# Diagonal blocks by four DMAs a slot and a reordered opening, in a recommender tower on one core

## The chip, the core and the metric

The kernel runs on 1 core of one Trainium2 chip. The metric is the time of an execution in device microseconds, as the median of several runs.

## What is computed

From 24 tables of rows of 16 numbers, 2048 samples of 24 ids pick their embeddings. Three layers of feature crossing follow, each weighting all pairs of a field of the embeddings and a row of the layer before, then a small dense tower with two ReLU layers.

```python
e = jnp.stack([tbl_0[ids[:, 0]], ..., tbl_23[ids[:, 23]]], axis=1)   # 2048 x 24 x 16
Xk = e
for W in (W0, W1, W2):                                               # 64 rows each
    Wr = W.reshape(24, Xk.shape[1], 64)
    Xk = jnp.einsum('bfd,bhd,fho->bod', e, Xk, Wr)
    outs.append(Xk.sum(axis=2))
h = jnp.concatenate(outs + [dense_ctx], axis=1)                      # 2048 x 208
h = jnp.maximum(h @ W_top1 + b_top1, 0.0)
h = jnp.maximum(h @ W_top2 + b_top2, 0.0)
y = h @ W_top3
```

## The kernel before

The 2048 samples are 16 tiles of 128. A tile is gathered, split into a rounded part and a rest, turned by TensorE, and makes 2 slots of 64 samples, 32 slots in all. A slot is 1024 columns (sample x position), as two halves of 512 on the two halves of the partitions. All engines run lists of instructions written out by hand, with semaphores between them; the order within a slot is that of the function `slot(q)` of each engine.

- GpSimd: `gather(t)`, 24 indirect DMAs a tile (L212).
- ScalarE and VectorE: `split_hi` (L231) and `split_lo` (L472) of a tile; PE `turn` (L569), 8 transposes into the PSUM pair called misc; ScalarE `copy_turned` (L240), 8 copies into x0p.
- Layer 1 of slot p: PE `add_pairs` three times (L586), ScalarE `square` (L250), PE `layer1` in three thirds (L593), ScalarE `copy_x1` (L260). It is done two slots ahead (p = q + 2), inside slot q; slots 2 and 4, which turn a tile that is needed at once, do it late.
- SP: `load_x1w(p)`, 8 DMAs (L194) that copy x1 into x1w, each row eight times; it is needed from slot p on.
- Layer 2 of slot q, 12 steps: PE `spread_x0` three times (L578) into ring0 and ring1 by turns, VectorE `product` (L483, 6 buffers), PE `contract` (L603, 4 instructions a step). VectorE also sums x1 (L488).
- Layer 3 of the slot before: ScalarE `copy_x2` (L267), PE `turn_x2` (L618), ScalarE `copy_x2t` (L274), PE `gram_of` (L628) with x2t against `diag`, blocks that hold the embeddings of 4 samples on diagonals; ScalarE `copy_gram` (L293); PE `sum_group` (L639) every fourth slot.
- The diagonals: in every slot PE `collect_x0t` (L610, 4 matmuls of 48 columns) brings x0 back with samples on the partitions into misc, and ScalarE `diagonals` (L282, 4 activations, each scaled by a column of `own_row`) writes them into `diag`.
- The dense tower (L648 to L665, at the end L673 to L691) follows every eight slots.

Before slot 0 come constants, the gathers of tile 0, four matmuls on weights that warm PE up (L833), the turn of tile 0 and layer 1 of slots 0 and 1. Layer 1 of slot 2 stands at the end of slot 0, that of slot 3 in slot 1.

## Time and profile before

| | |
|---|---|
| median of 3 runs | 724.4 us (723.88 to 725.9) |
| profiled execution | 724.22 us, of which the span of the profile is 722.4 us |
| TensorE matmul | busy 676.9 us (94%) |
| VectorE | busy 498.1 us (69%) |
| ScalarE | busy 339.6 us (47%) |
| GpSimd | busy 364.1 us (50%) |
| mean granted TensorE clock | 0.988 |

The busy share is of the span. A queue's or an engine's idle time costs only where another waits for it, so the chain of waits and the timelines are read beside it. Ends of matmuls are modelled: two rows of PE can overlap by a few hundredths, and the distance from start to start is the sounder length.

### The profile page before, as it was taken

How to read it: one execution, taken by the hardware profiler on the slowest of the kernel's cores; microseconds unless marked ns; L12 is line 12 of the kernel's file. 1: busy time of each engine (PE TensorE's matmuls, PEld its weight loads, DVE VectorE, ACT ScalarE, POOL GpSimd, SP SyncE). 2: the span in 40 equal slices, each digit the busy share in tenths (PEclk: the TensorE clock that was granted, in tenths of full speed). 3: DMA queues.
4: the chain of work that ended last, by engine and by line, in shares of the span. 5: the costliest groups of instructions: out<-in, count | busy, mean ns of one | idle time of the engine just before them, and what ended most of it. 6: DMA issues, size and time to landing. Idle time of an engine off the chain costs nothing.

```text
span 722.4 us, 11794 instructions
## 1 busy us (share of the span) xinstructions
PE 676.9 (94%) x4689; PEld 276.4 (38%) x4689; DVE 498.1 (69%) x476; ACT 339.6 (47%) x628; POOL 364.1 (50%) x388
## 2 busy tenths in 40 slices
PE   1378998989999999999999999999999999999998
PEld 0112343334334334343344433344333433344356
DVE  4006786868888668587888568487888569487950
ACT  1051545446555544545555554445555454444243
POOL 6777777777777774726666562726656000000000
PEclk9987999999999999999999999999999999999999
DMA  9028565636666636266666636366656626255500
GB/s 154 7 32 188 95 135 87 135 76 124 124 125 124 124 74 130 48 120 122 123 122 124 122 61 130 59 122 122 123 122 123 117 47 125 64 117 118 118 1 1
DMA packets 58116, 73.73 MB, mean 102 GB/s; under 512 B 18278, under 2 KB 25070, under 8 KB 58046
## 3 DMA queue, kind: packets, MB, share of 16 engines
q1 hardware_dynamic: 45773, 69.82, 48.7%
q0 software_dynamic: 12288, 3.17, 3.8%
q8 instruction: 37, 0.61, 0.3%
q14 instruction: 18, 0.14, 0.1%
HBM read 5.83 MB, written 0.01 MB: 8 GB/s over the span
## 4 chain that ended last, share of the span: by engine, by line
PE 91%; POOL 3%; ACT 2%; DMA 1%; issue 1%; SPq 0%; DVE 0%; ACTq 0%; DVEq 0%
PE acc L603 48%; PE acc L593 11%; PE ring L578 6%; PE misc L628 4%; PE ring L586 3%; PE misc L639 3%; PE ring L657 3%; POOL emb L212 3%; PE misc L618 3%; PE misc L569 2%; PE misc L610 2%; PE ring L648 2%; PE ring L649 1%; ACT x0p L240 1%; PE ring L683 1%
## 5 line engine op out<-in xcount | busy, mean ns | idle before, releaser
L483 DVE TENSOR_TENSOR prod<-ring,x1w 128x1024 f32<-128x1024 f32 x384 | 443.3, 1216 | 142.8 <-PE ring L578 132.7
L212 POOL DMA_INDIRECT emb<-in_table,idx x384 | 363.9, 948 | 193.3 <-issue 114.4
L603 PE MATMUL acc<-prod,w 128*64 128x512 f32 x1536 | 371.4, 607 | 4.4 <-DVE prod L483 2.2
L250 ACT ACTIVATE squares<-ring 120x1024 f32<-120x1024 f32 x94 | 96.0, 1025 | 196.3 <-PE ring L586 196.3
L603 PEld LDWEIGHTS acc<-prod,w 128*64 128x64 f32 x1536 | 97.5, 137 | 191.2 <-issue 133.9
L593 PE MATMUL acc<-squares,w 120*64 120x512 f32 x384 | 100.9, 613 | 1.3 <-ACT squares L250 1.2
L293 ACT ACTIVATE gram<-misc 128x400 f32<-128x400 f32 x64 | 53.5, 896 | 7.2 <-PE misc L628 7.2
L240 ACT ACTIVATE x0p<-misc 48x256 fp32r<-48x256 f32 x128 | 48.5, 379 | 15.7 <-PE misc L569 14.4
L578 PE MATMUL ring<-x0p,wide 48*128 48x512 f32 x192 | 48.3, 500 | 0.0
L578 PEld LDWEIGHTS ring<-x0p,wide 48*128 48x128 f32 x192 | 18.0, 184 | 79.2 <-issue 71.9
L282 ACT ACTIVATE diag<-misc,own_row 128x192 f32<-128x192 f32 x128 | 43.5, 439 | 7.3 <-PE misc L610 7.3
L593 PEld LDWEIGHTS acc<-squares,w 120*64 120x64 f32 x384 | 26.5, 139 | 52.1 <-issue 41.6
L586 PE MATMUL ring<-x0p,pair_sums 48*120 48x512 f32 x188 | 38.4, 406 | 7.0 <-ACT x0p L240 6.1
L488 DVE TENSOR_REDUCE sum<-x 128x32 f32<-128x512 f32 x32 | 34.1, 1065 | 13.4 <-ACT x L260 13.4
L260 ACT ACTIVATE x<-acc 128x512 f32<-128x512 f32 x32 | 19.2, 599 | 34.7 <-PE acc L593 34.5
L472 DVE TENSOR_TENSOR parts<-emb,parts 128x384 fp32r<-128x384 f32 x16 | 12.9, 807 | 24.7 <-ACT parts L231 24.6
L628 PE MATMUL misc<-diag,x2t 64*64 64x100 f32 x1024 | 29.4, 252 | 0.0
L628 PEld LDWEIGHTS misc<-diag,x2t 64*64 64x64 f32 x1024 | 23.1, 132 | 11.7 <-issue 11.7
L267 ACT ACTIVATE x<-acc 128x512 f32<-128x512 f32 x32 | 19.9, 620 | 10.3 <-PE acc L603 9.7
L231 ACT ACTIVATE parts<-emb 128x384 fp32r<-128x384 f32 x16 | 13.8, 865 | 23.0 <-DMA emb<-in_table,idx 22.9
L497 DVE TENSOR_TENSOR z<-z,odd_sums 64x256 f32<-64x256 f32 x8 | 3.4, 428 | 30.2 <-ACT odd_sums L314 30.2
L833 PE MATMUL acc<-w,ident 128*128 128x512 f32 x8 | 6.7, 1025 | 18.5 <-DMA emb<-in_table,idx 18.5
(71 smaller groups left out, 341.0 us busy)
## 6 DMA issues: line engine op xcount, KB each, us to landing
x1w<-x SPq DMA_DIRECT2D x256, 256.0 KB, 5.2
emb<-in_table,idx POOLq DMA_INDIRECT x384, 3.0
w<-in_w SPq DMA_DIRECT2D x3, 384.0 KB, 5.9
wt<-in_wt SPq DMA_DIRECT2D x1, 512.0 KB, 5.8
wt1a<-in_wt SPq DMA_DIRECT2D x1, 256.0 KB, 6.9
idx<-in_ids SPq DMA_DIRECT2D x1, 180.0 KB, 3.1
wt1b<-in_wt SPq DMA_DIRECT2D x1, 128.0 KB, 5.0
z0d<-in_dense_t SPq DMA_DIRECT2D x1, 128.0 KB, 5.2
```

What stands on the lines that cost most here:

```text
L212: nc.gpsimd.indirect_dma_start(out=emb[:, t % 2, f, :], out_offset=None, in_=x["tables"][f], in_offset=bass.IndirectOffsetOnAxis(ap=idx[:, ...
L240: last = nc.scalar.activation(cols.rearrange("p (g j e b) -> p e g j b", g=GC, e=2, b=CB)[:, odd], rows[:, r], copy)
L250: nc.scalar.activation(squares[:, c, :], sums.rearrange("p k c -> p (k c)"), ACT.Square)\
L282: last = nc.scalar.activation(diag[:, q % 2, :, b, 1:1 + F].rearrange("p (k g) f -> p k g f", k=2), misc[0][:, 0:CH * F].rearrange("p (g k ...
L293: nc.scalar.activation(gram[:, :, first:first + BB].rearrange("p f (g r b) -> p r g b f", r=2, b=CB)[:, part], misc[part][:, 0:G * CB * GF ...
L483: nc.vector.tensor_tensor(prod[:, (STEPS * q + s) % NZ, :], ring[n % 2].rearrange("p k c -> p (k c)"), x1w[:, q % 2, h, :], ALU.mult).then ...
L488: nc.vector.tensor_reduce(sum1[:, p * BB:(p + 1) * BB], x1[:, p % 2, :].rearrange("p (g d b) -> p g b d", d=D, b=CB), AX.X, ALU.add).then_ ...
L578: m = nc.tensor.matmul(ring[n % 2][:, k, :], wide[rows, f, :], x0p[rows, q // 2 % 2, q % 2, :], start=True, stop=True)
L586: m = nc.tensor.matmul(sums[0:ONE, k, :], pair_sums[rows, c, :], x0p[rows, p // 2 % 2, p % 2, :], start=True, stop=True)
L593: m = nc.tensor.matmul(acc[(p + 1) % 2][H * k:H * k + H, :], w0[:, c, :], squares[:, c, k * BLK:(k + 1) * BLK], start=c == 0, stop=c == 2)
L603: m = nc.tensor.matmul(acc[q % 2][H * k:H * k + H, :], w1[:, h * FGS + f, :], z[:, k * BLK:(k + 1) * BLK], start=s == 0, stop=s == STEPS - 1)
L628: m = nc.tensor.matmul(misc[part][H * k:H * k + H, g * width:(g + 1) * width], x2t[rows, g, k, :], diag[rows, q % 2, k * G + g, :, :], sta ...
```

## The change

- Diagonals: `collect_x0t` and `diagonals` go. ScalarE writes each tile once more with position and field exchanged (`turn_emb`, into emb_t); SP stores that to memory (`store_emb_t`) and loads the diagonals of a slot by four DMAs (`load_diag`), one for each of the 4 samples of a block. `gram_of` waits for them. So that the samples meet, `turn` reads the identity in another order, and `copy_gram` and `copy_sum1` write in another order.
- Opening: the first tile is split in two halves; ScalarE and VectorE share its copies into x0p. x1 of slot 0 is spread to x1w by PE (`spread_x1`, with `rows_of`) and copied by ScalarE (`copy_x1w`) in place of the 8 DMAs. Layer 1 of slot 1 follows that, with its sums in misc alone. Slot 0 carries no layer 1; slot 1 (`slot_one`) turns tile 1 first and carries layer 1 of slots 2 and 3.
- From slot 10 on ScalarE splits the next tile early in the slot and not at its end. Gathers of a tile also wait for `turn_emb` of the tile two before.

```diff
+        def x1_bank(p):
+            return acc[0 if p == 2 else (p + 1) % 2]
...
+            def store_emb_t(t):
+                sp.wait_ge(emb_t_done, t + 1)
+                sp.dma_start(x0_rows[t * TB:(t + 1) * TB, :], emb_t[:, t % 2, :, :].rearrange("p d f -> p (d f)"))\
+                  .then_inc(emb_t_stored[t % 2], 16)
+            def load_diag(q):
+                t = q // 2
+                sp.wait_ge(emb_t_stored[t % 2], stores_of(t))
+                if q < 2:
+                    sp.wait_ge(pads_zeroed, 3)
+                else:
+                    sp.wait_ge(gram_ready, q - 1)
+                rows = x0_rows[q * SB:(q + 1) * SB, :].rearrange("(c b r) (d f) -> b (r d) c f", r=2, b=CB, f=F)
+                for b in range(CB):
+                    sp.dma_start(diag[b::CB, q % 2, :, b, 1:1 + F], rows[b]).then_inc(diag_in[q % 2], 16)
+            for p in range(1, SLOTS):
                 load_x1w(p)
+                if p == 1:
+                    store_emb_t(0)
+                    store_emb_t(1)
+                if p >= 1:
+                    load_diag(p - 1)
+                if p % 2 == 1 and 3 <= p < SLOTS - 1:
+                    store_emb_t((p + 1) // 2)
+            load_diag(LAST)
...
+                    pool.wait_ge(emb_t_done, t - 1)
...
+            def copy_x1w(h, out):
+                act.wait_ge(x1_spread, h + 1)
+                nc.scalar.activation(x1w[:, 0, h, :], out.rearrange("p k c -> p (k c)"), copy).then_inc(x1w_spread, 1)
...
-            def diagonals(q):
-
-                act.wait_ge(x0t_ready, q + 1)
-                if q >= 2:
-                    act.wait_ge(gram_ready, q - 1)
-                for b in range(CB):
-                    last = nc.scalar.activation(diag[:, q % 2, :, b, 1:1 + F].rearrange("p (k g) f -> p k g f", k=2),
-                                                misc[0][:, 0:CH * F].rearrange("p (g k f) -> p k g f", k=2, f=F),
-                                                copy, scale=own_row[:, b:b + 1])
-                last.then_inc(diag_done, 1)
+            def turn_emb(t):
+                act.wait_ge(gathered[t % 2], gathers_of(t))
+                if t >= 2:
+                    act.wait_ge(emb_t_stored[t % 2], stores_of(t - 2))
+                nc.scalar.activation(emb_t[:, t % 2, :, :], emb[:, t % 2].rearrange("p f d -> p d f"), copy).then_inc(emb_t_done, 1)
...
+                if ahead is not None and q >= 10:
+                    split_hi(ahead)
+                    turn_emb(ahead)
...
+            act.wait_ge(gathered_most, 16 * MOST)
+            act.wait_ge(gathered[0], gathers_of(0))
+            for half in range(2):
+                cols = slice(half * D // 2, (half + 1) * D // 2)
+                nc.scalar.activation(parts[:, cols, 0:F], emb[:, 0].rearrange("p f d -> p d f")[:, cols], copy)\
+                    .then_inc(hi_done if half else hi_half, 1)
+            act.wait_ge(turn_half, 1)
+            for r in range(4):
+                for odd in range(2):
+                    rows = misc[0][64 * odd:64 * odd + TURNED].rearrange("p (j r g b) -> p r g j b", r=4, g=GC, b=CB)[:, r]
+                    cols = x0p[64 * (r % 2):64 * (r % 2) + TURNED, 0, r // 2, :]
+                    last = nc.scalar.activation(cols.rearrange("p (g k j e b) -> p k e g j b", g=GC, k=2, e=2, b=CB)[:, 0, odd], rows, copy)
+                if r == 1:
+                    last.then_inc(first_copied, 1)
+            last.then_inc(turn_copied, 1)
+            square(0, 0, 0)
+            square(0, 1, 1)
+            square(0, 2, 0)
+            copy_x1(0)
+            for h in range(HGS):
+                copy_x1w(h, ring[1] if h % 2 else pair)
+            for c in range(3):
+                square(1, c, None)
+            copy_x1(1)
+            turn_emb(0)
+            split_hi(1)
+            turn_emb(1)
+            copy_x2(0)
+            copy_turned(1)
+            square(2, 0, None)
+            square(2, 1, 1)
+            square(2, 2, None)
+            copy_x1(2)
+            copy_x2t(0)
+            square(3, 0, 0)
+            square(3, 1, None)
+            square(3, 2, None)
+            copy_x1(3)
+            copy_gram(0, 0)
+            copy_gram(0, 1)
+            for q in range(2, SLOTS):
...
+                if q == 0 and s < HGS:
+                    dve.wait_ge(x1w_spread, h + 1)
...
-                    if s == 7 and q == 0:
+                    if s == 1 and q == 1:
                         split_lo(1)
-                    if s == (7 if q > 0 else 11) and q + 1 < SLOTS:
+                    if s == 7 and q < 2:
+                        sum_x1(q)
+                    if s == 11 and q == 1:
+                        sum_x1(2)
+                    if s == 7 and 2 <= q < LAST:
                         sum_x1(q + 1)
...
-            split_lo(0)
-            sum_x1(0)
+            for half in range(2):
+                cols = slice(half * D // 2, (half + 1) * D // 2)
+                dve.wait_ge(hi_done if half else hi_half, 1)
+                nc.vector.tensor_tensor(parts[:, cols, F:2 * F], emb[:, 0].rearrange("p f d -> p d f")[:, cols],
+                                        parts[:, cols, 0:F].bitcast(F32), ALU.subtract).then_inc(lo_done if half else lo_half, 1)
+            dve.wait_ge(turned, 1)
+            for r in range(4):
+                for odd in range(2):
+                    rows = misc[1][64 * odd:64 * odd + TURNED].rearrange("p (j r g b) -> p r g j b", r=4, g=GC, b=CB)[:, r]
+                    cols = x0p[64 * (r % 2):64 * (r % 2) + TURNED, 0, r // 2, :]
+                    last = nc.vector.tensor_copy(cols.rearrange("p (g k j e b) -> p k e g j b", g=GC, k=2, e=2, b=CB)[:, 1, odd], rows)
+                if r % 2 == 1:
+                    last.then_inc(turn_helped, 1)
...
+                order = ident.rearrange("p (c b r) -> p c r b", r=2, b=CB)
                 for j in range(D // 2):
-                    m = nc.tensor.transpose(flat[:, j * 128:(j + 1) * 128],
-                                            parts[:, 2 * j:2 * j + 2, :].rearrange("b e p -> b (e p)").bitcast(F32), ident[:, :])
+                    if t == 0 and j == D // 4:
+                        m.then_inc(turn_half, 1)
+                        pe.wait_ge(lo_done, 1)
+                    m = nc.tensor.transpose(flat[:, j * 128:(j + 1) * 128].rearrange("p (c r b) -> p c r b", r=2, b=CB),
+                                            parts[:, 2 * j:2 * j + 2, :].rearrange("b e p -> b (e p)").bitcast(F32), order)
                 m.then_inc(turned, 1)
...
+            def spread_x1(h, out):
+                for k in range(2):
+                    m = nc.tensor.matmul(out[:, k, :], rows_of[64 * k:64 * k + 64, h, :], x1[64 * k:64 * k + 64, 0, :], start=True, stop=True)
+                m.then_inc(x1_spread, 1)
...
-            def collect_x0t(q):
-
-                for g in range(G):
-                    m = nc.tensor.matmul(misc[0][:, g * 2 * F:(g + 1) * 2 * F], x0p[:, q // 2 % 2, q % 2, g * 128:(g + 1) * 128],
-                                         collect[:, :, :].rearrange("p k f -> p (k f)"), start=True, stop=True)
-                m.then_inc(x0t_ready, 1)
...
+                pe.wait_ge(diag_in[q % 2], diags_of(q))
...
+            def slot_one():
+                turn(1)
+                contract(1, 0)
+                contract(1, 1)
+                pe.wait_ge(multiplied, products_of(2))
+                spread_x0(4)
+                contract(1, 2)
+                contract(1, 3)
+                pe.wait_ge(turn_copied, 2)
+                add_pairs(2, 0, None)
+                pe.wait_ge(multiplied, products_of(3))
+                add_pairs(2, 1, 1)
+                contract(1, 4)
+                pe.wait_ge(x2_copied, 1)
+                layer1(2, 0)
+                add_pairs(2, 2, None)
+                contract(1, 5)
+                layer1(2, 1)
+                spread_x0(5)
+                layer1(2, 2)
+                turn_x2(0)
+                contract(1, 6)
+                contract(1, 7)
+                pe.wait_ge(multiplied, products_of(4))
+                add_pairs(3, 0, 0)
+                contract(1, 8)
+                pe.wait_ge(x1_copied, 3)
+                pe.wait_ge(x2t_copied, 1)
+                layer1(3, 0)
+                add_pairs(3, 1, None)
+                spread_x0(6)
+                contract(1, 9)
+                pe.wait_ge(squared, 11)
+                add_pairs(3, 2, None)
+                contract(1, 10)
+                layer1(3, 1)
+                contract(1, 11)
+                layer1(3, 2)
+                gram_of(0)
...
+            pe.wait_ge(first_copied, 1)
+            pe.wait_ge(turn_helped, 1)
             add_pairs(0, 0, 0)
             add_pairs(0, 1, 1)
             pe.wait_ge(squared, 1)
             add_pairs(0, 2, 0)
-            layer1(0, 0)
-            layer1(0, 1)
-            add_pairs(1, 0, 1)
-            layer1(0, 2)
-            add_pairs(1, 1, 0)
-            layer1(1, 0)
-            add_pairs(1, 2, 1)
-            layer1(1, 1)
+            for c in range(3):
+                layer1(0, c)
             spread_x0(0)
+            pe.wait_ge(x1_copied, 1)
+            pe.wait_ge(turn_copied, 1)
+            pe.wait_ge(turn_helped, 2)
+            spread_x1(0, pair)
+            spread_x1(1, ring[1])
+            pe.wait_ge(x1w_spread, 1)
+            spread_x1(2, pair)
+            pe.wait_ge(x1w_spread, 2)
+            spread_x1(3, ring[1])
+            pe.wait_ge(x1w_spread, 3)
+            add_pairs(1, 0, None)
+            pe.wait_ge(x1w_spread, 4)
+            spread_x0(1)
+            for c in range(1, 3):
+                pe.wait_ge(squared, 3 + c)
+                add_pairs(1, c, None)
+                layer1(1, c - 1)
             layer1(1, 2)
-            pe.wait_ge(weights_in, 16 * 11)
             pe.wait_ge(ones_done, 3)
-            for q in range(SLOTS):
+            slot(0)
+            slot_one()
+            for q in range(2, SLOTS):
```

TensorE before, from the third pair sum of slot 0 to the first contractions (ring0, ring1, misc, acc0, acc1 are PSUM; rows with numbered buffers):

```order
L586 MATMUL ring0<-x0p,pair_sums 120x512 x2
L593 MATMUL acc1<-squares,w0 64x512 x4
L586 MATMUL ring1<-x0p,pair_sums 120x512 x2
L593 MATMUL acc1<-squares,w0 64x512 x2
L586 MATMUL ring0<-x0p,pair_sums 120x512 x2
L593 MATMUL acc0<-squares,w0 64x512 x2
L586 MATMUL ring1<-x0p,pair_sums 120x512 x2
L593 MATMUL acc0<-squares,w0 64x512 x2
L578 MATMUL ring0<-x0p,wide 128x512 x2
L593 MATMUL acc0<-squares,w0 64x512 x2
L603 MATMUL acc0<-prod,w1 64x512 x4
```

TensorE after the change, from layer 1 of slot 0 to the first contractions:

```order
L684 MATMUL ring0<-x0p,wide 128x512 x2
L690 MATMUL misc<-x1,rows_of 128x512 x2
L690 MATMUL ring1<-x1,rows_of 128x512 x2
L690 MATMUL misc<-x1,rows_of 128x512 x2
L690 MATMUL ring1<-x1,rows_of 128x512 x2
L698 MATMUL misc<-x0p,pair_sums 120x512 x2
L684 MATMUL ring1<-x0p,wide 128x512 x2
L698 MATMUL misc<-x0p,pair_sums 120x512 x2
L705 MATMUL acc0<-squares,w0 64x512 x2
L698 MATMUL misc<-x0p,pair_sums 120x512 x2
L705 MATMUL acc0<-squares,w0 64x512 x4
L715 MATMUL acc0<-prod,w1 64x512 x12
```

Layer 1 of slot 1 (into acc0) stood between the thirds of layer 1 of slot 0; now it stands behind the four spreads of x1, and its sums use misc alone. The first contractions are twelve instructions, six steps, in a row; before it was two steps.

TensorE in slot 1 after the change, from the turn of tile 1 on:

```order
L675 MATMUL misc<-ident,parts 128x128 x8
L715 MATMUL acc1<-prod,w1 64x512 x4
L684 MATMUL ring0<-x0p,wide 128x512 x2
L715 MATMUL acc1<-prod,w1 64x512 x4
L698 MATMUL misc<-x0p,pair_sums 120x512 x2
L698 MATMUL ring1<-x0p,pair_sums 120x512 x2
L715 MATMUL acc1<-prod,w1 64x512 x2
L705 MATMUL acc0<-squares,w0 64x512 x2
L698 MATMUL misc<-x0p,pair_sums 120x512 x2
L715 MATMUL acc1<-prod,w1 64x512 x2
L705 MATMUL acc0<-squares,w0 64x512 x2
L684 MATMUL ring1<-x0p,wide 128x512 x2
```

Here layer 1 of slot 2 (pair sums into misc and ring1, w0 into acc0) stands between the contractions of slot 1; before, it stood at the end of slot 0, behind the turn of tile 1.

SP after the change, behind the loads of weights (x_rows is memory, each row an issue; with what it waits for):

```order
L214 DMA x1w<-x 128x1x512 [waits x1_copied]
L214 DMA x1w<-x 128x1x512 x7
L220 DMA x_rows<-emb_t 128x384 [waits emb_t_done] x2
L233 DMA diag<-x_rows 32x8x24 [waits pads_zeroed,emb_t_stored0]
L233 DMA diag<-x_rows 32x8x24 x3
L214 DMA x1w<-x 128x1x512 [waits multiplied,x1_copied]
L214 DMA x1w<-x 128x1x512
```

The loads for slot 0 are gone, and the four loads of the diagonals stand behind each slot's x1w loads and ahead of the next slot's.

## Rows read from the trace of the kernel before

**Rows 1.** The page, part 4: the chain that ended last, by line, shares of the span.

```profile
PE 91%; POOL 3%; ACT 2%; DMA 1%; issue 1%; SPq 0%; DVE 0%; ACTq 0%; DVEq 0%
```

**Rows 2.** Timeline of PE: where slots 0 and 3 begin.

```profile
57.20 1.98 PE L603 MATMUL acc<-prod,w 128*64 128x512 f32 x4 [1.58 <-DVE prod L483]
...
120.33 1.94 PE L603 MATMUL acc<-prod,w 128*64 128x512 f32 x8 [0.70 <-ACT x L260]
```

**Rows 3.** DMA: issue of x1w's loads on SP (timeline), the ids' load (page, part 6).

```profile
670.73 10.62 SPq L194 DMA_DIRECT2D x1w<-x  x8
...
idx<-in_ids SPq DMA_DIRECT2D x1, 180.0 KB, 3.1
```

**Rows 4.** Stretches: length, busy us (count) by engine, granted clock, DMA share, GB/s.

```profile
43.50:46.90 3.40, 3.40 (x8) 0.64 (x8) 0.00 (x0) 1.26 (x2) 2.49 (x4) 0.50 0.06 7
46.90:50.30 3.40, 2.21 (x12) 0.76 (x12) 1.06 (x1) 1.78 (x3) 2.79 (x3) 1.00 0.08 7
50.30:53.70 3.40, 3.40 (x10) 0.57 (x6) 0.00 (x0) 1.68 (x2) 2.48 (x4) 0.50 0.87 122
...
57.10:67.40 10.30, 9.54 (x24) 2.85 (x26) 5.83 (x5) 2.22 (x5) 7.86 (x9) 0.50 0.91 181
...
81.90:99.10 17.20, 17.18 (x114) 6.53 (x114) 13.74 (x13) 7.37 (x12) 13.23 (x14) 1.00 0.66 130
```

**Rows 5.** Timeline of PE in a plain slot: start, length (us), line, operation.

```profile
307.88 0.50 PE L578 MATMUL ring<-x0p,wide 48*128 48x512 f32 x2
...
308.55 0.65 PE L618 MATMUL misc<-ident,x 128*128 128x128 f32 x4
308.96 0.60 PE L610 MATMUL misc<-collect,x0p 128*128 128x48 f32 x4
309.50 1.94 PE L603 MATMUL acc<-prod,w 128*64 128x512 f32 x8
...
319.38 0.39 PE L586 MATMUL ring<-x0p,pair_sums 48*120 48x512 f32 x2
```

**Rows 6.** Timeline, VectorE in the last two slots.

```profile
673.23 4.62 DVE L483 TENSOR_TENSOR prod<-ring,x1w 128x1024 f32<-128x1024 f32 x4 [1.38 <-PE ring L578]
...
678.76 18.18 DVE L483 TENSOR_TENSOR prod<-ring,x1w 128x1024 f32<-128x1024 f32 x16
```

**Rows 7.** Timeline of ScalarE in the opening, and at the end of slot 6.

```profile
38.13 3.11 ACT L240 ACTIVATE x0p<-misc 48x256 fp32r<-48x256 f32 x8 [3.16 <-PE misc L569]
41.91 2.85 ACT L250 ACTIVATE squares<-ring 120x1024 f32<-120x1024 f32 x3 [0.67 <-PE ring L586]
48.52 0.60 ACT L260 ACTIVATE x<-acc 128x512 f32<-128x512 f32 x1 [3.76 <-PE acc L593]
...
65.92 0.86 ACT L231 ACTIVATE parts<-emb 128x384 fp32r<-128x384 f32 x1 [1.01 <-DMA emb<-in_table,idx]
...
197.38 0.60 ACT L260 ACTIVATE x<-acc 128x512 f32<-128x512 f32 x1 [0.95 <-PE acc L593]
```

**Rows 8.** Timeline of VectorE in the plain slot of Rows 5.

```profile
308.50 4.62 DVE L483 TENSOR_TENSOR prod<-ring,x1w 128x1024 f32<-128x1024 f32 x4 [1.37 <-PE ring L578]
313.03 1.07 DVE L488 TENSOR_REDUCE sum<-x 128x32 f32<-128x512 f32 x1
314.56 4.62 DVE L483 TENSOR_TENSOR prod<-ring,x1w 128x1024 f32<-128x1024 f32 x4 [0.46 <-PE ring L578]
```

**Rows 9.** The chain of waits, in order of time: start, length, what.

```profile
271.81 3.58 PE acc L603 x16
...
285.75 7.07 PE ring L657 x16
```

**Rows 10.** Timeline of PE before the first turn.

```profile
37.05 1.04 PE L569 MATMUL misc<-ident,parts 128*128 128x128 f32 x8
```

**Rows 11.** Timeline of VectorE: slot 0's first and fourth product.

```profile
55.83 1.22 DVE L483 TENSOR_TENSOR prod<-ring,x1w 128x1024 f32<-128x1024 f32 x1 [5.61 <-DMA x1w<-x]
...
64.02 5.75 DVE L483 TENSOR_TENSOR prod<-ring,x1w 128x1024 f32<-128x1024 f32 x5 [1.55 <-DMA x1w<-x]
```

122 lines of the change are left out of this document (54 added, 68 removed).

## The prediction

> **What bounds the kernel now.** I read the chain of waits first: nine tenths of it are TensorE's own instructions [rows 1]. After the first 120 us the timeline of PE shows rows that follow each other without a gap, so there the time is what PE issues, counted from start to start. The 27 slots between 120.33 [rows 2] and 670.73, where slot 30 begins [rows 3], last 20.4 us each on the mean, a plain one 17.2, as slot 1 did [rows 4]. Inside a slot the four collecting matmuls start at 308.96 and the next contraction at 309.50 [rows 5]: 0.54 us of PE's time, though their busy time reads 0.60. Two stretches are not like this. From 37 to 82 us PE waits by turns for ScalarE, for x1w's loads and for VectorE, and runs in part at the lower of its two clock levels, a granted clock of 0.50 [rows 4]. And in the last two slots VectorE is the bound: its products run on without idle time from 673.23 to 696.9 [rows 6].
>
> **Part 1: no collecting, no `diagonals`.** Each slot loses 4 PE matmuls. The gap of 0.54 us closes, since the turn of x2 before them and the contraction after them wait for nothing else: the products of steps 2 and 3 are long done. In slots 30 and 31 the gain is zero, because VectorE's chain begins before the collecting of slot 30 [rows 6]. Slots 0 to 2 go into the opening below. 27 slots x 0.54 = **14.6 us**.
> ScalarE loses four activations a slot; it was idle half the time, so they count nothing, and what it gets (one more copy of a tile, 0.87 us, every second slot) hides too: in most slots it stands where the diagonals stood, and in slots 6 and 8 ahead of x1's copy, where ScalarE had 0.95 us of idle time [rows 7].
> Who becomes late next? VectorE. In a slot without a turn PE reaches the third pair sum 11.50 us after spreading x0 (307.88 to 319.38), and would then reach it after 10.96. VectorE's chain there is 0.62 us to the first product, 4.53 for four, 1.07 for the sum of x1 and 4.62 for four more: 10.84 [rows 5, 8]. That leaves 0.12 us. I take no loss; the bound on the other side is 0.1 us in each of about 15 slots, 1.5 us.
>
> **Part 2: the diagonals by DMA.** Four transfers a slot, each of 32 partitions x 8 pieces of 96 bytes, 1024 pieces in all, stand in SP's queue behind the slot's eight x1w loads and ahead of the next slot's. The eight take 10.62 us of issue [rows 3]; a mean slot of 19.9 us then leaves 9.2 us, 2.3 for each of the four, and a plain one of 16.7 us leaves 6.0; a lag there is made good in a longer one. The nearest row is the load of the ids, 1920 pieces of the same 96 bytes from the same memory, which landed 3.1 us after its issue [rows 3]: 1024 pieces are then 1.7 us of transfer. So the four take 1.7 us of the queue at the least, and 4 x 3.1 = 12.4 us at the most, if each takes as long as the ids did, one behind the other. I take some 4 us a slot, since each moves a seventh of the ids' pieces: hidden. The one wait added on PE, `diag_in` in front of the gram, is for data loaded a slot earlier; the store of the tile and the wait for its landing lie earlier still. Cost 0. The Trainium skill, "DMA: Bandwidth & Descriptors", section Specifications, speaks against such pieces: under 512 bytes the engine reads, modifies and writes. The ids load had such pieces and shows what they cost here; no time follows from the sentence alone.
>
> **Part 3: the turn's strided identity.** Each of 8 transposes a tile now reads its moving operand at a step of two elements. Nothing in the trace has such a read. Bounds: nothing (there is nothing it could save), or every read at half the pace, which adds 128 columns at 0.224 us per 512 (16 contraction instructions in 3.58 us [rows 9]), 0.056 x 8 = 0.45 us a tile, 6.3 us over the 14 tiles from the third on. I take nothing, because the turn is paced by loading weights as well (8 in 1.04 us [rows 10], where the columns alone would be 0.45).
>
> **Part 4: the opening.** First at full clock, then its price.
> (a) The first tile's halves gain nothing before the turn: PE is in its warm-up matmuls until 37.05 either way [rows 10]. The half turn at 37.6 lets ScalarE begin 0.5 us earlier, and it copies half as much: 8 x 0.29 (between 0.22 for tiny ones and 0.38 for the full ones), VectorE beside it. Pair sums start at 39.2, not 41.4. Squares at 40.0, three at 0.92 [rows 7]; x1 of slot 0 is copied at 44.7 instead of 49.1.
> (b) The loads took 6.7 us from there to the first product (49.12 to 55.83) and the fourth product came at 64.02 [rows 11]. Now PE spreads x1: two matmuls with 128 output columns at 0.44 us an instruction [rows 9], two instructions each, the two halves side by side, 0.9 us; then ScalarE's copy, 1.03 as a square. First product at **46.9**, the fourth at 50.4.
> (c) But contractions wait for x1 of slot 1, and its pair sums now share one buffer and stand behind the spreading: from 49.8, where the fourth copy ends, three squares of 1.0, between them two pair sums of 0.5 and at the end one third of the layer, 0.9, make 54.7, with the copy 55.3. Slot 0 starts at **55.4** instead of 57.20 [rows 2]; 1.8 us of nine are left.
> (d) Slot 0 then has 12 contractions of 0.90 and two spreads, 11.6 us, six products already waiting: 67.0. The turn of tile 1 comes next and waits for VectorE's second product of slot 1 and the low half, 69.1: a new wait of 2.1. (ScalarE could not have had tile 1 before 65.92 [rows 7].)
> (e) Slot 1 now carries both chains: turn 1.0, 12 contractions 10.8, 3 spreads 1.2, 6 pair sums 2.4, 6 thirds of layer 1 5.4, turn of x2 0.4, gram 0.9: 22.1, so slot 2 starts at **91.3** (before 99.1).
> (f) x1 of slot 2 is copied at 80.9, in the middle of slot 1 and no longer ahead of it. Its loads need 6.7 us to the first product and 14.9 to the fourth, as in (b): the fourth product ends at 97.0, where PE wants it at 94.8. With VectorE then behind, about 2.6 us of waiting. Slot 2: 21.2 (99.1 to 120.33 [rows 2]) - 0.54 + 2.6 = 23.3, and slot 3 starts at 114.6, say **115** (before 120.33): 5.3 us gained.
> (g) The clock. Before, three stretches (3.4, 3.4 and 10.3 us) ran at 0.50, each after PE had been partly idle [rows 4]; a PE-bound stretch at 0.50 loses half its length. The new opening waits as often up to 55.4 (busy about two thirds), and again at 67. I take three stretches of 3.4 us, of which 4 us are lost; bounds 0 and 8.5 (half of the 17.1 of before). Opening: 5.3 - 4.0 = **1.3 us** gained, between 5.3 gained and 3.2 lost.
>
> **Sum.** 14.6 + 1.3 = 15.9 us. The profiled execution took 724.22 us with a span of 722.4, and the median of the runs is 724.4, the same within 0.2. 724.2 - 15.9 = **708.3 us**.
>
> **The rivals.**
> A, the opening pays in full (15 in 100): the clock does not fall. For it: PE has no wait above 2.1 us after 44. Against it: 46.9 to 50.3 was two thirds busy (2.21 of 3.40) and the next stretch still ran at 0.50 [rows 4]. Gain 14.6 + 5.3: 704.3. The Trainium skill, "TensorE: Matmul & The Clock Gate", Part 1, states the rule on that side: the half clock comes back after idleness of a whole window. By that rule this rival would be the forecast; the trace disagrees with it at 50.3.
> B, the opening loses what it gains or more (20 in 100): more stretches at the low level, above all in (e), where every matmul counts, or x1w's fourth load later than in (f). 14.6 - 3.2: 712.8.
> C, the saving is not what it seems (12 in 100): VectorE takes over after all in most slots, or the strided turn reads slowly. For it: the 0.12 us left. Against: VectorE still has its waits of 1.37 and 0.46 us for the spreads [rows 8]. Half of 14.6 gone, or 6.3: 715.
> D, slower than before (5 in 100): SP's queue becomes the bound. x1w's loads stand behind the diagonals', so a slot can't be shorter than 10.6 us and the four. At the upper bound it lasts 10.6 + 12.4 = 23.0 us, 2.6 more than the mean of before: 724.2 + 27 x 2.6 - 1.3 = 793. It decides from 2.3 us a transfer on, and is slower than before from 2.5 (20.4 - 10.6, by four). Against it: 256 pieces each, where the ids' 1920 took 3.1 us in all.
> My forecast holds 48 in 100.
>
> **How the numbers follow.** The range takes A, the forecast and B, and most of C: 703 to 715. Outside lie D, the rest of C and a gain above A, about 2 in 10. What a measurement can tell from no change is 0.3%, 2.2 us. Faster by more than that are A, B, C and the forecast but for a tail: 0.93; within it 0.02; slower 0.05.
>
> **What would show it.** Right: start to start between the turn of x2 and the next contraction 0.41 to 0.43 us and no collecting; slots 0.54 us shorter from 3 to 29, the last two as long as before; first product near 47, slot 0 near 55 to 57, a wait before the turn of tile 1, slot 3 near 119. Wrong: VectorE named as releaser of pair sums in ordinary slots (C), turns over 1.04 us (C), `diag_in` or x1w's DMA as releaser after slot 3 (D), slot 3 starting outside 114 to 124 (A or B's size).

## The result, and the profile after

The changed kernel took 714.11 us, the median of 4 runs (713.96 to 715.83); the kernel before took 725.15 us beside it on the same chip (4 runs, 723.88 to 726.13). The ratio is 0.9854, with a 95% interval of 0.983 to 0.9878: 11.0 us less. The profiled execution has a span of 712.5 us where that of before had 722.4, 9.9 us less. The one microsecond between the two differences is that of the executions profiled: before, the profiled one (724.22 us) lies 0.9 us under the median, and after (714.26 us) 0.15 over it. Executions of one kernel differ mostly in the opening, as the profiles below show, where the granted clock is not the same in every run.

The page of the changed kernel: span, busy times, DMA in all, the main queue, and the chain that ended last by engine.

```profile
span 712.5 us, 11649 instructions
...
PE 665.6 (93%) x4577; PEld 261.7 (37%) x4577; DVE 503.0 (71%) x491; ACT 315.8 (44%) x529; POOL 364.1 (51%) x388
...
DMA packets 94083, 77.93 MB, mean 109 GB/s; under 512 B 53221, under 2 KB 62061, under 8 KB 94013
...
PE 87%; POOL 3%; ACT 3%; DVE 2%; issue 2%; DMA 1%; SPq 1%; ACTq 0%; DVEq 0%
```

TensorE is still what the kernel waits for, with 87% of the chain where it had 91% [rows 1].

**The slots.** The timeline of PE in a plain slot, which answers to [rows 5], and the turn of a tile (start, length, line, operation):

```profile
260.91 0.50 PE L684 MATMUL ring<-x0p,wide 48*128 48x512 f32 x2
261.25 0.40 PE L698 MATMUL ring<-x0p,pair_sums 48*120 48x512 f32 x2
261.57 0.66 PE L723 MATMUL misc<-ident,x 128*128 128x128 f32 x4
262.16 1.94 PE L715 MATMUL acc<-prod,w 128*64 128x512 f32 x8
...
365.01 1.17 PE L675 MATMUL misc<-ident,parts 128*128 128x128 f32 x8
```

From the turn of x2 to the contraction there are now 0.59 us (261.57 to 262.16). Before there were 0.95, of which 0.54 were called collecting [rows 5]. So a slot lost 0.36, and not 0.54. The starts of x2's turn tell the same for whole slots: a plain one went from 17.18 to 16.82, one with a tile's turn from 18.21 to 17.93. The missing 0.08 is the tile's turn, whose eight transposes read the identity at a step and write their bank in another order: 1.17 us long where the same row of before reads 1.09 in mid-kernel.

These rows are the turn of x2 that stands in slot 3 and the last one, that of slot 31's x2, first in the kernel before and then in the changed one, there with what follows the last turn:

```profile
122.86 0.66 PE L618 MATMUL misc<-ident,x 128*128 128x128 f32 x4
...
700.08 0.60 PE L618 MATMUL misc<-ident,x 128*128 128x128 f32 x4
...
121.39 0.66 PE L723 MATMUL misc<-ident,x 128*128 128x128 f32 x4
...
690.11 0.60 PE L723 MATMUL misc<-ident,x 128*128 128x128 f32 x4
690.54 0.60 PE L779 MATMUL ring<-z,wt1a 128*128 128x256 f32 x2
```

Between these two turns passed 577.2 us before (122.86 to 700.08) and now 568.7 (121.39 to 690.11): 8.5 us. Of the rest of the 9.9, 1.5 lie ahead of slot 3's turn (122.86 - 121.39), and -0.1 behind the last one (22.3 and 22.4).

**VectorE in the same slot**, as in [rows 8]:

```profile
261.52 4.62 DVE L563 TENSOR_TENSOR prod<-ring,x1w 128x1024 f32<-128x1024 f32 x4 [1.36 <-PE ring L684]
266.06 1.05 DVE L568 TENSOR_REDUCE sum<-x 128x32 f32<-128x512 f32 x1
267.22 4.62 DVE L563 TENSOR_TENSOR prod<-ring,x1w 128x1024 f32<-128x1024 f32 x4
272.35 4.62 DVE L563 TENSOR_TENSOR prod<-ring,x1w 128x1024 f32<-128x1024 f32 x4 [0.51 <-PE ring L684]
```

It still waits for PE's spreads, so it is not the bound. One slot is an exception: between x2's turns of slots 5 and 6 passed 18.27 us before and 18.35 now. There PE waits for a product, ahead of which stood the split of a tile, which waited for ScalarE:

```profile
168.69 0.49 PE L698 MATMUL ring<-x0p,pair_sums 48*120 48x512 f32 x2 [0.16 <-DVE prod L563]
...
165.56 0.82 DVE L550 TENSOR_TENSOR parts<-emb,parts 128x384 fp32r<-128x384 f32 x1 [0.25 <-ACT parts L275]
```

**SP's queue**: the issue of x1w's loads in slot 3 and of the diagonals behind them.

```profile
118.83 11.42 SPq L214 DMA_DIRECT2D x1w<-x  x8
130.35 4.93 SPq L233 DMA_DIRECT2D diag<-x_rows  x4
```

Four diagonals mostly take 4 to 5 us, and the eight loads beside them mostly 11.2 to 11.9, where the one row of before reads 10.6 [rows 3]. No wait of PE names the diagonals.

**The opening**: starts on PE (spreading of x1, slot 0, turn of tile 1, slot 2 and its two waits, slot 3), then VectorE's first product and its waits for x1w in slot 2.

```profile
44.87 1.13 PE L690 MATMUL misc<-x,rows_of 64*128 64x512 f32 x4 [0.26 <-ACT x L307]
...
56.25 2.33 PE L715 MATMUL acc<-prod,w 128*64 128x512 f32 x9 [0.74 <-issue]
...
69.79 1.18 PE L675 MATMUL misc<-ident,parts 128*128 128x128 f32 x8 [1.86 <-DVE parts L550]
...
93.19 1.94 PE L715 MATMUL acc<-prod,w 128*64 128x512 f32 x8
...
96.47 1.08 PE L715 MATMUL acc<-prod,w 128*64 128x512 f32 x4 [0.28 <-DVE prod L563]
99.72 4.65 PE L715 MATMUL acc<-prod,w 128*64 128x512 f32 x12 [2.17 <-DVE prod L563]
...
118.86 1.51 PE L715 MATMUL acc<-prod,w 128*64 128x512 f32 x6 [0.70 <-ACT x L307]
...
47.11 6.88 DVE L563 TENSOR_TENSOR prod<-ring,x1w 128x1024 f32<-128x1024 f32 x6 [6.68 <-ACT x1w L312]
...
89.09 1.23 DVE L563 TENSOR_TENSOR prod<-ring,x1w 128x1024 f32<-128x1024 f32 x1 [2.79 <-DMA x1w<-x]
...
98.44 3.49 DVE L563 TENSOR_TENSOR prod<-ring,x1w 128x1024 f32<-128x1024 f32 x3 [2.02 <-DMA x1w<-x]
```

PE waits for products, and the products wait for the loads of slot 2's x1w: the wait is on a DMA, though PE's row names VectorE. Stretches of the opening (length; busy us and count of PE, PEld, DVE, ACT, POOL; granted clock; DMA share; GB/s):

```profile
43.60:47.00 3.40, 3.00 (x14) 0.87 (x10) 0.00 (x0) 1.55 (x3) 2.49 (x4) 1.00 0.08 9
...
97.70:101.00 3.30, 1.23 (x6) 0.35 (x8) 2.56 (x3) 0.61 (x1) 2.39 (x4) 1.00 0.72 83
101.00:104.40 3.40, 3.40 (x10) 0.58 (x8) 3.40 (x4) 0.00 (x0) 2.79 (x3) 0.51 0.85 156
```

In this run the clock is at its upper level (1.00, 2.4 GHz) from the first turn up to 101, where it falls to the lower one (1.2 GHz) after a stretch in which PE was busy for 1.23 us of 3.30.

### The profile page after: what moved, and what is told of

It reads as the page before. It is cut to its first block, busy times and chain, and to the rows that moved or that the text cites. A ratio compares the mean times of both kernels' runs of the same rounds, so it can differ in the third digit from the quotient of the medians.

```text
span 712.5 us, 11649 instructions
## 1 busy us (share of the span) xinstructions
PE 665.6 (93%) x4577; PEld 261.7 (37%) x4577; DVE 503.0 (71%) x491; ACT 315.8 (44%) x529; POOL 364.1 (51%) x388
## 2 busy tenths in 40 slices
DMA packets 94083, 77.93 MB, mean 109 GB/s; under 512 B 53221, under 2 KB 62061, under 8 KB 94013
## 3 DMA queue, kind: packets, MB, share of 16 engines
q1 hardware_dynamic: 81741, 74.02, 55.4%
## 4 chain that ended last, share of the span: by engine, by line
PE 87%; POOL 3%; ACT 3%; DVE 2%; issue 2%; DMA 1%; SPq 1%; ACTq 0%; DVEq 0%
PE acc L715 46%; PE acc L705 11%; PE ring L684 5%; PE misc L734 4%; PE misc L745 3%; PE ring L698 3%; PE ring L763 3%; POOL emb L259 3%; PE misc L675 2%; PE misc L723 2%; DVE prod L563 2%; PE ring L754 2%; PE ring L755 1%; PE ring L789 1%; SPq L214 1%
## 5 line engine op out<-in xcount | busy, mean ns | idle before, releaser
L294 ACT ACTIVATE squares<-ring 120x1024 f32<-120x1024 f32 x89 | 91.0, 1025 | 190.2 <-PE ring L698 190.2
L705 PE MATMUL acc<-squares,w 120*64 120x512 f32 x384 | 98.0, 596 | 0.3 <-ACT squares L294 0.2
L284 ACT ACTIVATE x0p<-misc 48x256 fp32r<-48x256 f32 x120 | 45.4, 379 | 15.3 <-PE misc L675 13.1
L698 PE MATMUL ring<-x0p,pair_sums 48*120 48x512 f32 x178 | 35.8, 401 | 5.3 <-ACT x0p L284 2.8
L745 PE MATMUL misc<-gram,w 64*64 64x128 f32 x768 | 22.8, 271 | 0.8 <-ACT gram L341 0.8
L745 PEld LDWEIGHTS misc<-gram,w 64*64 64x64 f32 x768 | 20.9, 133 | 6.9 <-issue 5.2
L326 ACT ACTIVATE x2t<-misc 128x512 f32<-128x512 f32 x32 | 19.0, 592 | 7.8 <-PE misc L723 7.8
L763 PE MATMUL ring<-h,wt 128*128 128x512 f32 x48 | 21.4, 599 | 0.0
```

The costliest lines, as they stand in the source:

```text
L284: last = nc.scalar.activation(cols.rearrange("p (g j e b) -> p e g j b", g=GC, e=2, b=CB)[:, odd], rows[:, r], copy)
L294: nc.scalar.activation(squares[:, c, :], sums.rearrange("p k c -> p (k c)"), ACT.Square)\
L698: m = nc.tensor.matmul(sums[0:ONE, k, :], pair_sums[rows, c, :], x0p[rows, p // 2 % 2, p % 2, :], start=True, stop=True)
L705: m = nc.tensor.matmul(x1_bank(p)[H * k:H * k + H, :], w0[:, c, :], squares[:, c, k * BLK:(k + 1) * BLK], start=c == 0, stop=c == 2)
L745: m = nc.tensor.matmul(misc[k][H * odd:H * odd + H, 0:GP * BB], w2[rows, f, :], gram[rows, 1 + f, :], start=c == 0, stop=c == FC - 1)
L763: m = nc.tensor.matmul(ring[b][:, m_, :], wt2[:, k, m_ * 128:(m_ + 1) * 128], h1[:, k, :], start=k == 0, stop=k == 3)
```

## The experiments

Each time is the median against runs of the kernel before on the same chip (725.04 us for runs 1 to 4, 724.69 for 5, 6, 8 and 9, and 724.47 for 7, 10 and 11).

**1. Only the collecting and the diagonals away, in the kernel before.** This tells what the 14.6 us of the prediction are really worth.

```
-                collect_x0t(q)
...
-                diagonals(q)
...
-                    pe.wait_ge(diag_done, q + 1)
```

> The kernel before, with the collecting matmuls and the four diagonal activations left out and nothing in their place: the diagonals stay zero but for the ones' column, so layer 3 of every sample is left out. Theory S (switch): going from full-width weights (128 columns) to the contraction's 64-column ones costs 0.17 us whatever stood before it, so the four collecting matmuls were worth 0.36 us and not 0.54. Then turn of x2 to contraction falls from 0.95 to 0.59 us start to start, 28 slots (2 to 29) save 10.1 us and slots 0 and 1 another 0.7: span 711 to 712. Rival W: the missing 0.18 us is taken by something that the new code adds (strided identity, small DMA pieces). Then here the distance falls to 0.41, 28 x 0.54 = 15.1 us, span 706 to 707.

Measured: 714.51 us (713.25 to 716.14), ratio 0.9857 (0.9831 to 0.9882). The turn of x2 is followed by the contraction after 0.59 us. PE's timeline of this kernel, and a tile's turn with the old order:

```profile
306.19 0.66 PE L618 MATMUL misc<-ident,x 128*128 128x128 f32 x4
306.78 1.94 PE L603 MATMUL acc<-prod,w 128*64 128x512 f32 x8
...
366.48 1.09 PE L569 MATMUL misc<-ident,parts 128*128 128x128 f32 x8
```

A plain slot takes 16.82 here too, one with a turn 17.85. From slot 3's turn of x2 to the last, 567.7 us: 9.5 less than before. So the removal itself gives 0.36 a slot, in kernels with and without the new route. Before, x2's turn lasted 0.41 from start to start when the collecting followed it [rows 5]; without the collecting it lasts 0.59. So 0.18 us of the 0.54 came back behind x2's turn. That is theory S and not W: without any of the new code the distance is 0.59. Whether the 0.18 had stood behind the collecting before, or came with its going, these rows don't tell.

**2. The old opening with the diagonals by DMA.** The kernel before, with `store_emb_t`, `load_diag`, `turn_emb`, the new order of the turn and the copies that belong to it in place of the collecting.

```
-                collect_x0t(q)
...
+                if p >= 1:
+                    load_diag(p - 1)
...
+                pe.wait_ge(diag_in[q % 2], diags_of(q))
```

> The opening of before with the new diagonals (DMA, reordered turn). Theory O: the new opening is worth almost nothing, since slots 0 to 2 alone save three collectings, about 1.1 us, of the 1.5 us by which slot 3 starts earlier: slot 3 starts at 119.2 to 119.5, span 712.7 to 713.3 against 712.5 of the change. Rival P: the opening is worth what the prediction's walk gave at full clock (5.3 us), the rest being lost elsewhere: span 715 to 718.

Measured: 717.02 us (716.49 to 718.25), ratio 0.9895 (0.9874 to 0.9916). All slots from 3 on last as long as in the changed kernel. The reordering of the opening is thus worth 717.02 - 714.11 = 2.9 us, not the little that theory O expected here; the two medians come from different sets of runs, in which the kernel before took 725.04 and 725.15 us. The intervals of the two ratios just touch (0.9874 to 0.9916 and 0.983 to 0.9878), and the profiles agree, with slot 3's turn of x2 at 124.55 and 121.39. This profile shows the lower clock twice:

```profile
40.00:46.50 6.50, 5.54 (x16) 1.55 (x16) 0.00 (x0) 3.06 (x4) 4.98 (x6) 0.51 0.09 7
...
63.00:70.60 7.60, 6.20 (x14) 1.48 (x16) 5.98 (x6) 1.61 (x2) 5.72 (x7) 0.50 0.86 178
```

**3. No stores and no loads of the diagonals**, in the changed kernel.

```
-                if p >= 1:
-                    load_diag(p - 1)
...
-                pe.wait_ge(diag_in[q % 2], diags_of(q))
```

> The change without stores of the tiles and loads of the diagonals (they stay zero but for the ones' column, layer 3 is left out); ScalarE still writes emb_t. Theory S: the DMAs are hidden, slots from 3 on keep their lengths (turn of x2 to contraction 0.59), only x1w's eight loads fall from 11.4 to 10.6 us of issue, and slot 2's wait for the fourth shrinks by up to 1 us: span 711 to 712.5. Rival W: the DMAs cost the missing 0.18 us in each slot: distance 0.41, span 706 to 707.5.

Measured: 714.54 us (712.65 to 716.19), ratio 0.9866 (0.9843 to 0.989). The slots are the same to 0.02 us and the time is that of the changed kernel within the runs' spread: the DMAs are hidden. In slot 2 PE's one wait is 2.06, where the changed kernel had 0.28 and 2.17, so at most 0.4 us of the lateness of x1w is due to the diagonals' transfers. This profiled execution kept the upper clock level through the whole opening (1.00 from 36 to 119.9), and slot 3 starts at 117.45:

```profile
117.45 1.94 PE L709 MATMUL acc<-prod,w 128*64 128x512 f32 x8 [0.70 <-ACT x L301]
```

**4. No loads of x1w for slot 2.**

```
             for p in range(1, SLOTS):
-                load_x1w(p)
+                if p != 2:
+                    load_x1w(p)
```

> The change without x1w's loads for slot 2, whose products then use slot 0's x1w (layer 2 of slot 2 is left out in that sense). Theory L: the late loads cost the 2.45 us of PE's two waits in slot 2 and, behind them, the stretch at half clock, 2.0 us: slot 3 starts at 114 to 115 instead of 118.86 and the span is 708 to 709. Rival V: VectorE, behind by its own order, would have been late anyway and only half comes back: slot 3 at 116.5, span 710.5.

Measured: 711.65 us (709.63 to 712.18), ratio 0.9821 (0.9803 to 0.984), as theory L has it. Slot 2 has no wait for a product, the clock stays at 1.00 in the profiled run, and slot 3 starts 4.5 us earlier than in the changed kernel:

```profile
114.36 1.94 PE L716 MATMUL acc<-prod,w 128*64 128x512 f32 x8 [0.70 <-ACT x L308]
```

The late loads cost the changed kernel 2.5 us by the medians, their waits and the slow stretch behind them together.

**5. The identity in the new order, copied once.** The transposes of a tile then read this copy and write their bank in plain order.

```
-                order = ident.rearrange("p (c b r) -> p c r b", r=2, b=CB)
...
-                    m = nc.tensor.transpose(flat[:, j * 128:(j + 1) * 128].rearrange("p (c r b) -> p c r b", r=2, b=CB),
...
+                    m = nc.tensor.transpose(flat[:, j * 128:(j + 1) * 128],
...
+            nc.vector.tensor_copy(ident_p.rearrange("p (c r b) -> p c r b", r=2, b=CB),
+                                  ident.rearrange("p (c b r) -> p c r b", r=2, b=CB)).then_inc(picks_done, 1)
```

> The changed kernel with one edit: VectorE writes a second identity with its columns already in the new order (one copy at the start), and the 128-point transposes of a turn read it whole, instead of reading the first identity and writing their bank with a strided order. It computes the same. Theory I (the order in which the transposes move their operand costs 10 ns on each of 8, 1.03 against 1.11 us a turn): a turn takes 1.02 to 1.03 again, the slots with a turn 17.85 instead of 17.93, slots without one stay, and the time is about 1.1 us less (14 turns of 0.08), 713 us. Rival: the 0.08 comes from something else (the bank's write pattern of the turn's neighbours, what the engine did before): turns stay at 1.11 and the time is unchanged.

Measured: 714.02 us (712.65 to 715.59), ratio 0.9858 (0.9842 to 0.9874). A tile's turn:

```profile
364.83 1.09 PE L677 MATMUL misc<-ident_p,parts 128*128 128x128 f32 x8
```

The length is that of before, slots with a turn take 17.85, and from slot 3's turn of x2 to the last pass 567.5 us, 1.2 less than in the changed kernel. Theory I holds for the stage. The median of the whole kernel does not show it: runs of one kernel lie 2 to 4 us apart, and this profile's opening was 0.4 us longer (slot 3's turn of x2 at 121.80).

**6. x2's turn between spreading and pair sum.**

```
                 if q >= 1:
+                    turn_x2(q - 1)
                 if plain:
                     add_pairs(p, 0, n % 2)
-                if q >= 1:
-                    turn_x2(q - 1)
```

(Cut to the calls: the waits of `turn_x2` move with it, and those of `add_pairs` stay in front of their call.)

> The changed kernel with x2's turn moved ahead of the first pair sum in each slot from 2 on, so that between the four 128-point transposes and the next contraction a pair sum (2 matmuls, 48 rows, 120 columns of weights) stands. It computes the same. In the changed kernel 0.17 us of idle time stands between the last transpose and the contraction's first weight load. Theory S (it is a step from transposes to the 64-column contraction, and is paid only where the one follows the other): from the start of the spreading matmuls to the contraction after them 1.25 us becomes 1.08 to 1.17, slots without a turn 16.59 become 16.4 to 16.5, and the kernel 2 to 4 us faster. Rival 1 (a fixed price of transposes, which comes wherever they stand): 1.25 and 16.59 stay, no change of the time. Rival 2 (each change between forms costs as much as this one): the same or slower by up to 2 us.

Measured: 721.87 us (717.45 to 722.16), ratio 0.9946 (0.9926 to 0.9965): 7.8 us slower than the changed kernel, against theory S and beyond what rival 2 allowed. The same place as above:

```profile
265.07 0.49 PE L684 MATMUL ring<-x0p,wide 48*128 48x512 f32 x2
265.50 0.66 PE L723 MATMUL misc<-ident,x 128*128 128x128 f32 x4
266.08 0.50 PE L698 MATMUL ring<-x0p,pair_sums 48*120 48x512 f32 x2
266.51 1.94 PE L715 MATMUL acc<-prod,w 128*64 128x512 f32 x8
```

From start to start: spreading 0.43 (was 0.34), turn 0.58 (was 0.59), pair sum 0.43 (was 0.32). The turn keeps its price with another form behind it, and the two 48-row groups, which stood side by side, pay 0.1 each for standing apart. A plain slot takes 17.01 instead of 16.82, and from slot 3's turn to the last it is 5.7 us. The other 2.2 of the 7.9 between the two profiles lie ahead of slot 3's turn, where this run had stretches at the lower clock (0.91 on the mean of 40 to 60) and a wait in slot 2 of 2.79.

**7. x2's turn ahead of both.** This was to tell the price of standing apart from that of following transposes.

```
                 if q >= 1:
+                    turn_x2(q - 1)
                     spread_x0(n + 1)
                 if plain:
                     add_pairs(p, 0, n % 2)
-                if q >= 1:
-                    turn_x2(q - 1)
```

(Cut in the same way.)

> The changed kernel with x2's turn ahead of both the spreading matmuls and the first pair sum in each slot from 2 on. It computes the same. The run with x2's turn between the two was slower by 0.18 us a slot: spreading 0.33 became 0.43, the pair sum 0.33 became 0.43, the turn stayed at 0.59. Theory N (a group of 2 matmuls of 48 rows costs 0.33 where another such group stands beside it and 0.43 where it stands between groups of 128 rows, and the turn costs 0.59 whatever follows): with the two groups side by side again the slots are 16.59, 16.82 and 17.93 as in the changed kernel, and the time is 714. Rival F (it is what follows the transposes that pays: a 48-row group behind them costs 0.1 more): the slots are 0.1 longer, and the time is some 3 us more, 717.

Measured: 721.03 us (719.76 to 722.48), ratio 0.9944 (0.9924 to 0.9964). The time contradicts both theories, but the rows tell the three prices apart: turn 0.58, spreading 0.34, pair sum 0.33, as theory N has it, and slots with a tile's turn stay at 17.93. Only those without one grow, 17.15 instead of 16.82, and by something else. x2's turn with what follows it, PE's third spreading and pair sum in such a slot, and VectorE beside them:

```profile
263.44 0.66 PE L723 MATMUL misc<-ident,x 128*128 128x128 f32 x4
264.02 0.50 PE L684 MATMUL ring<-x0p,wide 48*128 48x512 f32 x2
264.36 0.40 PE L698 MATMUL ring<-x0p,pair_sums 48*120 48x512 f32 x2
...
274.24 0.49 PE L684 MATMUL ring<-x0p,wide 48*128 48x512 f32 x2
274.80 0.49 PE L698 MATMUL ring<-x0p,pair_sums 48*120 48x512 f32 x2
...
270.15 9.34 DVE L563 TENSOR_TENSOR prod<-ring,x1w 128x1024 f32<-128x1024 f32 x8
```

The pair sum starts 0.56 us after the spreading, when the fourth of eight products is done (270.15 + 4.6 = 274.8), and VectorE's 8 products run without a gap where the changed kernel has one of 0.51. The spreading that starts its chain now comes 0.6 us later in the slot, and VectorE became the bound in slots without a turn. This is the mechanism of rival C, and it shows how little room there is: less than 0.6 us.

**8. The low halves of tile 1 ahead of slot 1's products.**

```
-                    if s == 1 and q == 1:
+                    if s == 11 and q == 0:
                         split_lo(1)
```

> The changed kernel with VectorE's part of tile 1's split (the low halves, 0.78 us) moved from behind slot 1's second product to ahead of slot 1's first. It computes the same. In the changed kernel the turn of tile 1 waits 1.86 us for it (PE at 69.79). Theory T (the wait is VectorE's order alone, the gather having landed by 66.2): the turn starts at 68.0 to 68.2, its wait is 0 to 0.2, and slot 1 ends 1.7 to 1.9 us earlier; what reaches slot 3 is less if the loads of slot 2's x1w do not move: they are issued from x1 of slot 2, which moves by the same 1.8, so slot 3's start moves by 1.8 as well and the time is 712.3. Rival: slot 1's products are later by 0.8 and the contractions wait for them instead: 0.8 of it goes back, 713.1.

Measured: 714.13 us (713.77 to 715.72), ratio 0.9862 (0.9848 to 0.9876): no gain, theory T missed. ScalarE, VectorE and PE:

```profile
66.89 0.85 ACT L275 ACTIVATE parts<-emb 128x384 fp32r<-128x384 f32 x1 [10.39 <-DMA emb<-in_table,idx]
...
67.77 0.80 DVE L550 TENSOR_TENSOR parts<-emb,parts 128x384 fp32r<-128x384 f32 x1 [1.39 <-ACT parts L275]
...
68.63 1.17 PE L675 MATMUL misc<-ident,parts 128*128 128x128 f32 x8 [1.08 <-DVE parts L550]
```

The tile's gather is what ends last: ScalarE waits for it until 66.89. The wait of the turn shrank by 0.78, from 1.86 to 1.08. But a contraction behind it now waits 0.32 for a product, and the waits in slot 2 grew from 2.45 in all to 2.84, so that slot 3 starts at 118.84 as before.

**9. Slot 2's chain earlier in slot 1, with the edit of 8.** `slot_one` from behind `spread_x0(4)` on:

```
                 pe.wait_ge(turn_copied, 2)
                 add_pairs(2, 0, None)
                 contract(1, 2)
                 pe.wait_ge(multiplied, products_of(3))
                 add_pairs(2, 1, 1)
                 contract(1, 3)
                 pe.wait_ge(x2_copied, 1)
                 layer1(2, 0)
                 add_pairs(2, 2, None)
                 layer1(2, 1)
                 spread_x0(5)
                 layer1(2, 2)
                 contract(1, 4)
                 contract(1, 5)
                 turn_x2(0)
```

> The same as the run before it, and besides in slot 1 slot 2's chain is written earlier: its pair sums behind contractions 1, 2 and 3 instead of 3, 3 and 4, its layer-1 matmuls ahead of contractions 4 and 5. It computes the same. Theory L (what the changed opening loses is that x1 of slot 2 and so its eight loads, 11.4 us of issuing and some 4 of landing, come too late for slot 2's products; without those loads the time was 711.65): x1 of slot 2 is copied at 78 to 79 instead of 82, some 3.5 us earlier, of which 1.9 only follows the earlier turn; the waits in slot 2 (0.28 and 2.17) shrink by 1.6 to 0.8 or nothing, the stretch at half clock at 101 to 104.5 goes or shortens, slot 3 starts at 114 to 116 instead of 118.9, and the time is 709.5 to 711. Rival: ScalarE becomes what slot 1 waits for (the squares of slot 2 behind its other copies): the time is that of the run before it.

Measured: 711.42 us (710.76 to 712.76), ratio 0.9824 (0.9811 to 0.9837), 2.7 us below the changed kernel. Slot 2's wait is 0.72 instead of 2.17 and 0.28, the clock stays at 1.00, slot 3 starts at 116.03. Where 4 took the loads away, this one only issues them earlier, and gets as much by the medians. Theory L holds, but not its size: x1 of slot 2 is copied at 80.22 instead of 81.62, 1.4 us earlier and not 3.5.

**10. Both that gave something**, 5 and 9.

> Both edits that gave something, together: tile 1's low halves and slot 2's chain earlier, and the second identity. It computes the same. The first took the changed kernel's median from 714.1 to 711.4, the second took a turn from 1.11 to 1.03. Theory (they touch different stretches and add): from slot 3's turn of x2 to the last one 568.7 becomes 567.5, the slots with a turn are 17.85, slot 3 starts near 116, and the time is 710.3, which is below both kernels of the change. Rival: what the turns give back disappears in the spread of the clock's phases at the opening, 711.4 and the same.

Measured: 709.75 us (709.51 to 710.36), ratio 0.979 (0.977 to 0.981). The wait in slot 2 and the start of slot 3:

```profile
97.53 3.34 PE L717 MATMUL acc<-prod,w 128*64 128x512 f32 x12 [0.61 <-DVE prod L564]
...
115.36 1.94 PE L717 MATMUL acc<-prod,w 128*64 128x512 f32 x8 [0.70 <-ACT x L308]
```

From slot 3's turn of x2 to the last, 567.45. Run 5's 1.2 us are there in the slots, and the median is 1.7 us below that of run 9; this is the fastest of all versions.

**11. The changed kernel once more, on the same chip as 7 and 10.**

> The changed kernel as it is, beside the others on the same chip, so that they can be set against it. 714.1 again, between 713 and 716.

Measured: 714.75 us (713.29 to 715.89), ratio 0.9862 (0.9838 to 0.9886). Version 10 is 5.0 us below it, and 7 is 6.3 us above.

## Why the prediction was right in part

The forecast was 708.3 us, and 714.11 was measured: the direction holds, and the gain was 11.0 us of the 15.9 forecast. The time lies near the upper end of the range of 703 to 715, which was there for rival C. Point by point:

**Part 1, the collecting: the term was mis-sized.** It took 27 x 0.54 = 14.6 us from a start-to-start interval of the removed instructions alone, and said that the contraction would follow x2's turn after 0.41. It follows after 0.59. The interval that counts is that from the instruction ahead to the one behind, 0.95, and what it becomes, 0.59, which no row of before showed. In the 27 slots from 3 to 29 the removal gave 9.3 us (run 1, without the last two intervals): 26 times 0.36, and nothing in slot 5, where VectorE and ScalarE set the time. The last two slots gave 0.0 and 0.2, where nothing was forecast.

**The slack of VectorE** was right in that it sufficed, except in slot 5. Run 7 used it up and lost 0.33 a slot without a turn.

**Part 2, the DMAs** cost nothing (run 3), and some 4 us of issue a slot was the right size: 3.7 to 6.0. That pieces under 512 bytes are to be avoided (the Trainium skill, "DMA: Bandwidth & Descriptors", Specifications) did not decide here: 53221 such packets, where before had 18278, passed unseen behind TensorE.

**Part 3, the strided identity,** was taken at nothing. The turn's new order, in which the bank is written in another order too, costs 0.08 us a turn, 1.0 us over the 13 turns from slot 3 on (runs 1 and 5), between the bounds of 0 and 6.3.

**Part 4, the opening**: first product at 47.11 (46.9), slot 0 at 56.25 (55.4), wait of tile 1's turn 1.86 (2.1), waits in slot 2 2.45 (2.6), slot 3 at 118.86 (near 119). That slot 3 came near 119 is in part luck, for two steps were off and cancelled. The walk at full clock was too short: it put slot 3 at 114.6, and run 3, whose profile kept the upper level and had slightly shorter waits, has it at 117.45. Slot 0 started 0.9 us late, slot 1 took 23.4 us from its turn to slot 2 (22.1 forecast), and slot 2 had the rest. And the clock cost less than the 4 us taken: one stretch of 3.4 us at the lower level, late, and none of those expected before 67; between run 3's start of slot 3 and this one lie 1.4 us.

From before to after, the profiles give the whole stretch ahead of slot 3's turn 1.5 us, where 1.3 was forecast, and the medians some 2.6 (11.0 - 8.5 + 0.1). Both hold three collectings saved, which run 2 has saved too; against run 2 the reordering alone gave 2.9. The old opening spent longer at the lower level: the three stretches of 17.1 us [rows 4] and at least 14.1 in run 2, against 3.4. Slot 3's turn of x2 came at 122.86, 123.43 and 124.55 in its three profiles, and between 119.98 and 121.80 in four with the new opening (the changed kernel twice, runs 3 and 5). That the clock is the reason for all of this was not tried.

The sum by what was measured: 9.3 - 1.0 + 0.2 (last slot) + 1.5 (opening) - 0.1 (end) = 9.9 us, the difference of the spans. Of the 6.0 us that the forecast has in excess of it, 5.3 are the collecting and 1.0 the turns; the last slot, the opening and the end take back 0.3.

**The rivals.** A did not come, and would not have been worth 5.3 us: even in run 3's profile, at the upper level throughout, slot 3 starts only 2.9 us before that of the kernel before (117.45 and 120.33). B did not come either, as the opening gained. Of rival C, "VectorE takes over" held in one slot and "the strided turn reads slowly" at a sixth of its bound; its time of 715 is close to the one measured, but its mechanism was not the cause. D was far off. On the clock: before, it fell after PE had been busy for 2.21 of 3.40 us [rows 4], and now after 1.23 of 3.30, and neither stretch was idle throughout. By the rule (the Trainium skill, "TensorE: Matmul & The Clock Gate", Part 1) the half clock comes back after idleness of a whole window; these two stretches disagree, with 2.21 and 1.23 us of work. In turn, between 43.6 and 47.0 PE was busy for 3.00 of 3.40 and kept the clock. Which of such stretches costs the clock differs from run to run of one kernel, and no run here settled what decides it.

## What to carry to other kernels

Price a removal by the interval from the instruction ahead of it to the one behind it, and leave a doubt for what those two will cost side by side: here a third of the removed 0.54 us came back. Keep matmuls of the same few rows next to each other, and look at the slack of the engine beside before moving anything that it waits for, even by half a microsecond. Where a chain is moved into a slot, follow it to the loads that it triggers: 2.7 us more lay in issuing eight loads 1.4 us earlier (run 9).

## What the runs showed of the hardware

- Four transposes of 128 points take 0.41 us from start to start with the collecting matmuls behind them, and 0.59 with a 64-column contraction, a 48-row spreading or a 48-row pair sum behind them (runs 1, 6 and 7). With what the collecting had in common, weights of 128 rows and 128 columns, one more row agrees: the last turn of x2 stands ahead of such a matmul (L779, into another bank) and takes 0.43 (690.11 to 690.54). So the 0.18 may be the price of going from weights of the full 128 rows and columns to smaller ones; in the kernel before it would then have stood behind the collecting. That is argued from rows, and no run varied it alone.
- A group of two 48-row matmuls of 512 columns takes 0.33 beside another such group and 0.43 between groups of 128 rows (run 6).
- A transpose whose identity is read at a step of two elements into a bank written in another order costs 10 ns more, 0.08 for eight (runs 1 and 5); which of the two sides pays is open.
- The granted clock fell to 0.50 after stretches in which TensorE was busy for a third to two thirds of the time, not in each run at the same place. Runs of one kernel lay up to 4.7 us apart (run 6); that the clock is all of this was not shown.
